# Mixture of experts on unscaled rows, routing vectors in PSUM, squares of the group norm on ScalarE

## The chip, the cores and the metric

The kernel runs on one core of a Trainium2 chip. TensorE multiplies matrices and transposes them by an identity, VectorE and GpSimd do elementwise work and reductions (GpSimd on SBUF alone), ScalarE applies functions with a scale and a bias, and SyncE issues the transfers. The time is the device time of one execution in microseconds.

## The reference

The input is x with 8 images of 64 channels by 64 x 64 pixels, in float32. The last stage, a recurrent layer, and the second attention are unchanged here. What matters is the first half:

```python
x = x + _L0_conv_ref(_ln_c(x), ...)          # attention with softmax over the pixels, then group norm in 8 groups
t = _to_tokens(x)                            # 8 x 4096 tokens of 64 values
t = t + _L0_ffn_ref(_ln_t(t), router_w, router_b, expert_w, expert_b)
...
def _L0_ffn_ref(x, router_w, router_b, expert_w, expert_b):
    router_probs = jax.nn.softmax(x @ router_w + router_b, axis=-1)      # 8 experts
    top_p, top_i = jax.lax.top_k(router_probs, 2)
    top_p = top_p / jnp.sum(top_p, axis=-1, keepdims=True)
    expert_out = jnp.einsum('bnd,edc->bnec', x, expert_w) + expert_b
    gathered = jnp.take_along_axis(expert_out, top_i[..., None], axis=2)
    return jnp.einsum('bnk,bnkc->bnc', top_p, gathered)
```

`_ln_t` takes a token's mean off and divides by its deviation. With two experts chosen, the gates are 1/(1+e) and e/(1+e), e being the exponential of the second logit less the first.

## The kernel before, in words

Two images share the 128 partitions, so the work is 4 pairs of images, cut into 32 chunks of 512 columns. Each stage is a block in which every engine has its own list of steps. `steps` writes the first steps out, then loops over four steps at a time, and writes out the rest; `chunk(k, u, d)` is the chunk that lies d steps ahead, so one step works on several chunks at once. All waits are semaphores set by hand, and each engine works in the order of its list.

`softmax_apply` adds the attention's result to Y: ScalarE scales a 128 x 128 matrix zw (L606), TensorE multiplies (L617) into one of two PSUM banks, VectorE adds (L626) and takes statistics (L630). `group_norm_factors` aggregates these (L656) and averages over the groups.

`experts` runs 8 steps ahead. Within a step:

- ScalarE applies the group norm as an affine function while it reorders the values (L874, four instructions), TensorE transposes them (L944), ScalarE copies them into xst (L853), GpSimd adds the input xin (L800), and SyncE stores xst to X.
- TensorE centres the rows and takes the routing logits in the same product (L201). ScalarE squares (L208), VectorE sums (L214), ScalarE gets the reciprocal deviation by a logarithm and an exponential (L218, L222), VectorE scales the centred rows (L228) and the logits (L233). TensorE transposes the scaled rows back (L929), ScalarE copies them to xs (L841), and SyncE spreads xs into dup, both halves twice.
- For two chunks at a time VectorE does the routing: `first` in one step (L1007 to L1024), `second` in the next (L1034 to L1049). ScalarE takes the exponential of all shifted logits (L884) and of the second maximum (L846). GpSimd forms the gates and splits them into bf16 parts (L805 to L820).
- TensorE transposes the gates (L956), ScalarE copies them to gT (L862). Eight products with a selection matrix spread them over the partitions: six into two banks for VectorE (L896), two into a third for GpSimd, which cannot read PSUM and gets them by a ScalarE copy (L904, L832). VectorE (L999) and GpSimd (L791) multiply them with dup, and four groups of expert products (L916) sum up in one bank, together with the bias (L950). VectorE adds that bank to X (L1071) at the start of the next step.

Around the experts stand the attention's first part and, behind them, the second attention, which starts with loads from X when all engines have reached its block.

Of the kernel before, what the change touches and what calls it, by code (L numbers as in the profile page):

```python
# [43 lines left out]
         ("EB", P), ("COPY0", 1), ("COPY1", 1), ("COPY2", 1)]  # L44
# [75 lines left out]
NormSide = namedtuple("NormSide", "cen sq xT ssum ln rstd")  # L120
NormParts = namedtuple("NormParts", "center square sums rstd scale logits")
# [63 lines left out]
def norm_parts(nc, m, s, side, eps):  # L185
# [7 lines left out]
    def rstd_of(par, n):  # L193
        return heads(tiles(side.rstd[par], 2), 1).to_broadcast([P, T, 2, n])

    def center(pe, i, xst):
        if after(i, 1):
            pe.wait_ge(s.norm, i)
            pe.wait_ge(s.lg, i)
# [16 lines left out]
    def rstd(act, i, par):  # L216
        act.wait_ge(s.ssum, i + 1)
        nc.scalar.activation(side.ln[par], side.ssum[par], ACT.Ln, scale=1.0 / C, bias=eps).then_inc(s.ln, 1)  # L218
        act.wait_ge(s.ln, i + 1)
        if after(i, 2):  # L220
            act.wait_ge(s.lg, i - 1)
        nc.scalar.activation(side.rstd[par], side.ln[par], ACT.Exp, scale=-0.5).then_inc(s.rstd, 1)  # L222
# [7 lines left out]
    def logits(dve, i, par, lg):  # L230
# [3 lines left out]
                                rstd_of(par, E), ALU.mult).then_inc(s.lg, 1)  # L234

    return NormParts(center=center, square=square, sums=sums, rstd=rstd, scale=scale, logits=logits)


# [353 lines left out]
def softmax_apply(nc, m, r):  # L592

    s = m.sems("z0", "zw", "z", "y")
    zw = [m.work[:, PAIRS * P + a * P:PAIRS * P + (a + 1) * P] for a in range(2)]
    zP = m.PS[0:2]
    r.st = m.keep(NCH * 6)

    with nc.Block() as block:
        @block.scalar  # L600
        def _(act):
            def step(k, u):
                i, two, _, _ = chunk(k, u, 0)
                if after(i, 2):
                    act.wait_ge(s.z, i - 1)
                nc.scalar.activation(zw[two], m.work[:, cols(pair_of(k, u, 0)[0], P)], ACT.Copy,  # L606
                                     scale=r.fq[:, cols(i, 1)]).then_inc(s.zw, 1)
            steps(act, 0, step)
# [12 lines left out]
        def _(dve):  # L621
            def step(k, u):
                i, two, _, _ = chunk(k, u, 1)
                if live(i):
                    dve.wait_ge(s.z, i + 1)
# [974 lines left out]
```

## Time and profile before

| | us |
|---|---|
| three timed runs | 851.33, 851.44, 848.73 |
| profiled execution | 851.57 |
| its span | 849.7 |
| TensorE busy | 731.1 (86%) |
| VectorE busy | 683.4 (80%) |
| ScalarE busy | 505.9 (60%) |
| GpSimd busy | 414.1 (49%) |

The span runs from the first to the last instruction that the profile shows. Busy time is the union of an engine's instructions; matmuls are pipelined, so their records overlap and a record is longer than the engine's slot for it. The distance between two starts gives the slot. A stretch's granted clock is TensorE's, 1.00 being 2.4 GHz and 0.50 being 1.2 GHz.

### The profile page before, as it was taken

What the parts mean: (1) busy time and instruction counts of PE and PEld (TensorE: products, weight loads), DVE (VectorE), ACT (ScalarE), POOL (GpSimd) and SP (SyncE); (2) the same over time, 40 slices, a digit from 0 to 9 for tenths busy, and PEclk for the clock granted to TensorE, in tenths of its full rate; (3) what the DMA queues carried; (4) which work ended last, traced back from release to release, by engine and by line L of the source; (5) the groups of instructions that cost most, each with busy time, mean ns of one, the idle gap of its engine ahead of it and who ended that gap; (6) DMA issues with size and microseconds to landing.
All of it is one profiled execution on the core that took longest, in us unless ns stands there. A gap on an engine that the chain in (4) does not pass through costs nothing. (4 is left out here: it accounts for less than half of the span.)

```text
span 849.7 us, 17837 instructions
## 1 busy us (share of the span) xinstructions
PE 731.1 (86%) x4266; PEld 410.9 (48%) x4266; DVE 683.4 (80%) x1937; ACT 505.9 (60%) x1116; POOL 414.1 (49%) x823
## 2 busy tenths in 40 slices
PE   6999994883489999999999997899996899986980
PEld 3666663222444334334334322677773455545870
DVE  4999996794358888989898875677775699987998
ACT  2666662234777787887787621366663255555990
POOL 3555550001256656666656662566551366660380
PEclk9999997895669999999999999799997899998995
DMA  4222110002344444444444320221210344430009
GB/s 140 72 67 74 62 38 1 1 0 99 113 125 111 115 123 111 113 123 111 112 123 109 88 51 25 88 76 74 76 61 1 141 171 173 176 133 0 1 24 373
DMA packets 40672, 78.00 MB, mean 92 GB/s; under 512 B 5424, under 2 KB 5552, under 8 KB 40496
## 3 DMA queue, kind: packets, MB, share of 16 engines
q1 hardware_dynamic: 40624, 77.46, 29.0%
q8 instruction: 19, 0.31, 0.1%
q14 instruction: 29, 0.24, 0.1%
HBM read 18.71 MB, written 16.78 MB: 42 GB/s over the span
## 5 line engine op out<-in xcount | busy, mean ns | idle before, releaser
L999 DVE TENSOR_TENSOR YA<-PS,YA 128x512 f32<-128x512 f32 x192 | 129.0, 675 | 13.1 <-PE PS L896 12.0
L916 PE MATMUL PS<-YA 128*64 128x512 f32 x512 | 138.4, 619 | 0.2 <-DVE YA L999 0.2
L791 POOL TENSOR_TENSOR YA<-YA 128x512 f32<-128x512 f32 x64 | 81.8, 1299 | 88.9 <-ACT YA L832 88.3
L874 ACT ACTIVATE YA<-YA,small 64x256 f32 (+1 forms) x128 | 106.9, 835 | 4.1 <-issue 1.5
L317 POOL TENSOR_TENSOR YA<-YA 128x512 f32<-128x512 f32 x64 | 66.8, 1044 | 58.6 <-DVE YA L304 31.1
L271 DVE BATCH_NORM_STATS2 YA<-PS 128x6 f32<-128x64 f32 x512 | 73.2, 216 | 25.4 <-PE PS L263 25.4
L800 POOL TENSOR_TENSOR YA<-YA 128x512 f32<-128x512 f32 x32 | 40.8, 1275 | 98.0 <-ACT YA L853 97.1
L896 PE MATMUL PS<-YA 128*128 128x512 bf16 x192 | 68.9, 389 | 9.0 <-DVE YA L999 7.6
L414 PE MATMUL PS<-YA,W 128*128 128x512 f32 (+1 forms) x128 | 67.2, 607 | 0.0
L308 ACT ACTIVATE YA<-YA,W 128x8 f32<-128x8 f32 x64 | 19.3, 301 | 73.2 <-POOL YA L291 73.2
L832 ACT COPY YA<-PS 128x512 f32<-128x512 f32 x64 | 37.5, 585 | 38.0 <-PE PS L916 35.3
L317 POOL TENSOR_TENSOR X<-X 128x512 f32<-128x512 f32 x32 | 33.4, 1044 | 46.8 <-DVE X L304 45.6
L896 PEld LDWEIGHTS PS<-YA 128*128 128x128 bf16 x192 | 16.1, 97 | 73.0 <-DVE YA L999 48.8
L1350 DVE TENSOR_SCALAR PS<-YA,small 128x256 f32 (+1 forms) x112 | 47.8, 485 | 1.4 <-ACT work L1359 0.6
L263 PE MATMUL PS<-W,YA 128*128 128x128 f32 x256 | 40.8, 285 | 8.0 <-DVE YA L304 4.4
L304 DVE TENSOR_TENSOR YA<-PS,YA 128x512 f32<-128x512 f32 x64 | 43.7, 683 | 4.3 <-POOL YA L285 2.3
L214 DVE TENSOR_REDUCE YA<-YA 128x8 f32<-128x512 f32 x32 | 21.8, 681 | 30.6 <-ACT YA L208 30.6
L449 ACT ACTIVATE X<-PS,small 128x512 f32<-128x512 f32 x32 | 22.0, 687 | 39.6 <-DVE small L500 39.6
L263 PEld LDWEIGHTS PS<-W,YA 128*128 128x128 f32 x256 | 31.6, 147 | 28.8 <-issue 22.7
L201 PE MATMUL PS<-W,YA 128*128 128x144 f32 x256 | 42.6, 315 | 2.1 <-POOL YA L800 2.1
L271 DVE BATCH_NORM_STATS2 X<-PS 128x6 f32<-128x64 f32 x256 | 36.6, 216 | 9.0 <-PE PS L263 9.0
L1071 DVE TENSOR_TENSOR X<-X,PS 128x512 f32 (+1 forms) x32 | 22.0, 688 | 24.9 <-PE PS L916 24.9
(199 smaller groups left out, 1790.3 us busy)
## 6 DMA issues: line engine op xcount, KB each, us to landing
X<-YA SPq DMA_DIRECT2D x64, 256.0 KB, 2.3
YA<-YA SPq DMA_DIRECT2D x128, 128.0 KB, 2.4
X<-x_dram SPq DMA_DIRECT2D x32, 256.0 KB, 2.8
YA<-x_dram SPq DMA_DIRECT2D x32, 256.0 KB, 2.8
YA<-X SPq DMA_DIRECT2D x32, 256.0 KB, 2.3
x_scratch<-YA SPq DMA_DIRECT2D x32, 256.0 KB, 2.2
out_dram<-X SPq DMA_DIRECT2D x16, 512.0 KB, 5.0
W<-wpk_dram SPq DMA_DIRECT2D x1, 1032.0 KB, 6.3
```

Of the source, the lines that this page charges most:

```text
L201: mm = nc.tensor.matmul(centered(P + 2 * E)[:, t, :], xst[:, t * P:(t + 1) * P], both, start=True, stop=True)
L263: mm = nc.tensor.transpose(side.tok[par][:, t * P:(t + 1) * P], xst[:, t * P:(t + 1) * P], m.w("I"))
L271: ins = nc.vector.bn_stats(side.st[par][:, 6 * g:6 * (g + 1)], side.tok[par][:, g * C:(g + 1) * C])
L304: nc.vector.tensor_tensor(views(side.xT[four]), views(side.tok[par][:, :]), mean, ALU.subtract).then_inc(s.cent, 1)
L317: nc.gpsimd.tensor_tensor(views(side.xT[four]), views(side.xT[four]), groups(side.rstd[par]), ALU.mult).then_inc(s.norm, 1)
L414: nc.tensor.matmul(qP[:, :], wq, xs_at(i, two), start=True, stop=True).then_inc(s.q, 1)
L791: nc.gpsimd.tensor_tensor(xg[q], xg[q], dup[four][q % 2], ALU.mult).then_inc(s.xgp, 1)
L874: ins = nc.scalar.activation(tst[two][odd * C:(odd + 1) * C, :].rearrange("p (r h c) -> p c r h", h=2, c=C)[:, :, :, h], Yr[q, cols(a, C), ...
L896: nc.tensor.matmul(gbP[q % 2][:, :], sel[:, q * P:(q + 1) * P], gT[two], start=True, stop=True).then_inc(s.bcd, 1)
L916: mm = nc.tensor.matmul(moP[h * C:(h + 1) * C, :], mw("WE")[:, e * C:(e + 1) * C], xg[2 * e + h], start=False, stop=(e == E // 2 - 1), ski ...
L999: nc.vector.tensor_tensor(xg[q], gbP[q % 2][:, :], dup[four][q % 2], ALU.mult).then_inc(s.xgd, 1)
L1350: nc.vector.tensor_scalar(as_column(bank[h][par]), column(Ws, h, j), r.ba, None, ALU.mult).then_inc(u[h], 1)
```

## The change

It has five parts.

1. *Experts on raw rows.* The rows that the experts get are neither centred nor scaled. The centring is multiplied into the expert weights once (CEN times WE, a product of 256 columns and a VectorE copy in the preparation), and the scale goes into the gates. The scaling (before L228), the transposes back (before L929), the copy xs (before L841) and the buffers xT and xs are gone. dup is loaded from xst, which has four buffers instead of two; rstd has four too.
2. *Bias.* It must not get the scaled gates, so both scaled and plain gates are transposed, three parts of each kind in a row of 6 x 16, and the bias takes two products (ebp, ebq) instead of one.
3. *Gates.* The exponential of all shifted logits is gone. GpSimd multiplies the first choice by 1/(1+e) and the second by e/(1+e), then by the deviation: nine operations instead of seven, and they wait for the end of `second`, not for its fifth operation.
4. *PSUM.* The logits, the remainder `left` and mw1 move from SBUF into bank 5, which only VectorE uses. The gate products for VectorE keep two banks (2 and 4), those for GpSimd bank 6; the transposed gates share bank 3 with the transposes of the affine result.
5. *Squares of the group norm by ScalarE.* In `softmax_apply` VectorE adds and sums in one instruction, GpSimd scales zw and makes the negative mean, ScalarE squares with the mean as bias and sums. The factors are formed from these in small operations.

The order within a step changes too.

```diff
@@ norm_parts
     def center(pe, i, xst):
         if after(i, 1):
-            pe.wait_ge(s.norm, i)
             pe.wait_ge(s.lg, i)
...
-    def scale(dve, i, par):
-        dve.wait_ge(s.rstd, i + 1)
-        if after(i, 2):
-            dve.wait_ge(s.xsp, i - 1)
-        nc.vector.tensor_tensor(heads(tiles(side.xT[par])), heads(centered()), rstd_of(par, C), ALU.mult).then_inc(s.norm, 1)
@@ softmax_apply
+        @block.gpsimd
+        def _(pool):
+            nc.gpsimd.memset(part, -1.0 / CH).then_inc(s.part, 1)
+            pool.wait_ge(s.part, 1)
+
+            def step(k, u):
+                i, two, _, _ = chunk(k, u, 2)
+                if live(i):
+                    if after(i, 2):
+                        pool.wait_ge(s.z, i - 1)
+                    nc.gpsimd.tensor_tensor(zw[two], m.work[:, cols(pair_of(k, u, 2)[0], P)],
+                                            r.fq[:, cols(i, 1)].to_broadcast([P, P]), ALU.mult).then_inc(s.zw, 1)
+                i, _, _, _ = chunk(k, u, 0)
+                if live(i):
+                    pool.wait_ge(s.y, i + 1)
+                    nc.gpsimd.tensor_tensor(r.nmean[:, cols(i, 1)], total[:, cols(i, 1)], part, ALU.mult).then_inc(s.mean, 1)
+            steps(pool, 4, step)
...
-                    nc.vector.tensor_tensor(m.Y[:, cols(i)], m.Y[:, cols(i)], zP[two][:, :], ALU.add).then_inc(s.y, 1)
...
-                    nc.vector.bn_stats(r.st[:, cols(i, 6)], m.Y[:, cols(i)])
-            steps(dve, 4, step)
+                i, two, _, _ = chunk(k, u, 0)
+                dve.wait_ge(s.z, i + 1)
+                nc.vector.scalar_tensor_tensor(m.Y[:, cols(i)], zP[two][:, :], 1.0, m.Y[:, cols(i)], ALU.mult, ALU.add,
+                                               accum_out=total[:, cols(i, 1)]).then_inc(s.y, 1)
...
+                nc.scalar.activation(sqP[two][:, :], m.Y[:, cols(i)], ACT.Square, bias=r.nmean[:, cols(i, 1)],
+                                     accum_out=r.m2[:, cols(i, 1)]).then_inc(s.sq, 1)
@@ group_norm_factors, VectorE
-            for a in range(PAIRS):
-                link(dve, nc.vector.bn_aggr(mvv[:, a, :], st[:, a, :, :]))
+            link(dve, nc.vector.tensor_reduce(means, by_pair(r.nmean), AX.X, ALU.add))
+            link(dve, nc.vector.tensor_scalar(means, means, -1.0 / PER, None, ALU.mult))
+            link(dve, nc.vector.tensor_tensor(by_pair(sq), by_pair(r.nmean), spread(means, PER), ALU.add))
+            link(dve, nc.vector.tensor_tensor(sq, sq, sq, ALU.mult))
+            link(dve, nc.vector.scalar_tensor_tensor(sq, r.m2, 1.0 / CH, sq, ALU.mult, ALU.add))
+            link(dve, nc.vector.tensor_reduce(v, by_pair(sq), AX.X, ALU.add))
             dve.wait_ge(s.p, 1)
...
@@ experts, buffers
+    routed = Carver(m.PS[5])
+    lg = [routed(n) for _ in range(2)]
+    left, mw1 = routed(n), routed(G)
...
+    gtP = turnP[:, 0:256].bitcast(BF16)
+    gbD, gbG = [m.PS[2], m.PS[4]], m.PS[6]
@@ experts, GpSimd
             def step(k, u):
                 weigh(k, u, ND)
-                weigh(k, u, ND + 1)
...
+                    nc.gpsimd.tensor_tensor(xst[four], xst[four], xin[two], ALU.add).then_inc(s.xa, 1)
+                weigh(k, u, ND + 1)
...
+                    pool.wait_ge(s.next, LINKS * (pair + 1))
+                    nc.gpsimd.tensor_tensor(er, e2, rec, ALU.mult).then_inc(s.g, 1)
+                    nc.gpsimd.tensor_tensor(e3(gate1), e3(oh1), spread(rec, E), ALU.mult).then_inc(s.g, 1)
...
+                    nc.gpsimd.tensor_tensor(e3(gate2), e3(oh2), spread(er, E), ALU.mult).then_inc(s.g, 1)
...
+                    nc.gpsimd.tensor_tensor(gates[:, n:3 * n].rearrange("p (c f) -> p c f", c=2),
+                                            gate1.unsqueeze(1).to_broadcast([P, 2, n]),
+                                            gate2.unsqueeze(1).to_broadcast([P, 2, n]), ALU.add).then_inc(s.g, 1)
...
+                    nc.gpsimd.tensor_tensor(e3(gates[:, 0:n]), e3(gates[:, n:2 * n]), spread(factor, E),
+                                            ALU.mult).then_inc(s.g, 1)
...
+                    nc.gpsimd.tensor_tensor(part(0, 3), copies(gates, 3), zeros(3), ALU.add).then_inc(s.g, 1)
...
+                    nc.gpsimd.tensor_tensor(copies(rest, 2), copies(gates, 2), part(0, 2), ALU.subtract).then_inc(s.g, 1)
+                    nc.gpsimd.tensor_tensor(part(1, 3), copies(gates, 3), part(0, 3), ALU.subtract).then_inc(s.g, 1)
...
+                    nc.gpsimd.tensor_tensor(part(2, 2), copies(rest, 2), part(1, 2), ALU.subtract).then_inc(s.g, 1)
@@ experts, ScalarE (affine is one of the four instructions of before L874)
             def step(k, u):
                 gates_out(k, u, ND)
...
+                affine(k, u, 0)
...
+                    norm.square(act, i)
...
+                affine(k, u, 1)
+                affine(k, u, 2)
+                affine(k, u, 3)
@@ experts, TensorE
                 i, two, _, _ = chunk(k, u, 7)
                 if live(i):
-                    pe.wait_ge(s.t, i + 1)
-                    if after(i, 2):
-                        pe.wait_ge(s.xs, i - 1)
+                    pe.wait_ge(s.t, 4 * (i + 1))
+                    if after(i, 6):
+                        pe.wait_ge(s.gt, i - 5)
...
                     nc.tensor.matmul(moP[:, :], ebp, gT[two], start=True, stop=False, skip_group_check=True)
+                    nc.tensor.matmul(moP[:, :], ebq, gT[two], start=False, stop=False, skip_group_check=True)
```

On TensorE a whole step stands in a row as follows before, from the first thing behind the last expert products. L896 are gate products for VectorE, L904 for GpSimd, L916 expert products.

```order
L929 MATMUL PS<-W,YA 128x128 x4
L896 MATMUL PS<-YA 128x512
L904 MATMUL PS<-YA 128x512
L201 MATMUL PS<-W,YA 128x144 x4
L896 MATMUL PS<-YA 128x512
L944 MATMUL PS<-W,YA 128x128 x4
L950 MATMUL PS<-YA 128x512
L956 MATMUL PS<-YA,work 128x128 x4
L916 MATMUL PS<-YA 64x512 x2
L896 MATMUL PS<-YA 128x512 x2
L916 MATMUL PS<-YA 64x512 x2
```

The same place after the change (L919, L927 and L939 are the three kinds, L200 centres, L958 transposes the affine result, L965 and L966 are the bias, L978 transposes the gates):

```order
L919 MATMUL PS<-YA 128x512
L200 MATMUL PS<-W,YA 128x144 x4
L927 MATMUL PS<-YA 128x512
L958 MATMUL PS<-W,YA 128x128 x4
L919 MATMUL PS<-YA 128x512
L965 MATMUL PS<-YA 128x512
L966 MATMUL PS<-YA 128x512
L919 MATMUL PS<-YA 128x512 x2
L978 MATMUL PS<-YA,work 128x128 x4
L939 MATMUL PS<-YA 64x512 x4
```

The transposes back are gone, the bias has two products, and gate products 4 and 5 stand ahead of all expert products instead of between the first and the second group.

On VectorE, from the addition to X on, in a step with `second`, before (L999 multiplies a gate bank with dup, L1034 to L1049 are `second`):

```order
L1071 TENSOR_TENSOR X<-X,PS 128x512
L1038 TENSOR_TENSOR work<-work,YA 128x128
L999 TENSOR_TENSOR YA<-PS,YA 128x512
L1040 TENSOR_REDUCE YA<-work 128x16
L999 TENSOR_TENSOR YA<-PS,YA 128x512
L1042 TENSOR_TENSOR work<-work,YA 128x128
L214 TENSOR_REDUCE YA<-YA 128x8
```

And after, in a step with `first` (L1033 to L1048; L1025 multiplies, L213 sums the squares, L226 scales the logits):

```order
L1093 TENSOR_TENSOR X<-X,PS 128x512
L1033 TENSOR_TENSOR PS<-PS,YA 128x128
L1025 TENSOR_TENSOR YA<-PS,YA 128x512
L1035 TENSOR_REDUCE YA<-PS 128x16
L1025 TENSOR_TENSOR YA<-PS,YA 128x512
L213 TENSOR_REDUCE YA<-YA 128x8
L1025 TENSOR_TENSOR YA<-PS,YA 128x512 x2
L1037 TENSOR_TENSOR PS<-PS,YA 128x128
L1041 SCALAR_TENSOR_TENSOR work<-PS,YA 128x128
L226 TENSOR_TENSOR PS<-PS,YA 128x64
L1044 TENSOR_REDUCE PS<-work 128x16
```

The addition to X is now the first of a step, the first two multiplications of the next chunk close it, and the routing's vectors are read from PSUM.

## Rows read from the trace of the kernel before

**Rows 1.** Busy time by stretch: us, PE, PEld, DVE, ACT, POOL, PEclk, DMA share, GB/s.

```profile
151.00:193.00 42.00, 36.65 (x64) 10.27 (x64) 38.53 (x65) 12.51 (x32) 0.00 (x0) 0.95 0.00 0
198.00:255.00 57.00, 33.76 (x134) 23.08 (x134) 25.90 (x69) 41.61 (x70) 19.23 (x23) 0.63 0.37 111
255.00:482.00 227.00, 219.93 (x1127) 93.56 (x1125) 199.54 (x425) 178.03 (x321) 147.35 (x160) 1.00 0.43 114
```

**Rows 2.** Timeline, VectorE's additions to X (start, duration in us, idle time before).

```profile
255.26 0.69 DVE L1071 TENSOR_TENSOR X<-X,PS 128x512 f32<-128x512 f32 x1 [0.30 <-PE PS L916]
...
482.57 0.69 DVE L1071 TENSOR_TENSOR X<-X,PS 128x512 f32<-128x512 f32 x1 [0.52 <-PE PS L916]
...
527.10 0.69 DVE L1071 TENSOR_TENSOR X<-X,PS 128x512 f32<-128x512 f32 x1 [2.04 <-PE PS L916]
```

**Rows 3.** Timeline of TensorE in one step; last, the waits from 291 to 471.

```profile
345.81 0.66 PE L929 MATMUL PS<-W,YA 128*128 128x128 f32 x4
346.31 0.38 PE L896 MATMUL PS<-YA 128*128 128x512 bf16 x1
...
348.43 0.38 PE L950 MATMUL PS<-YA 128*128 128x512 bf16 x1
348.65 0.39 PE L956 MATMUL PS<-YA,work 128*128 128x128 bf16 x4
...
352.34 0.39 PE L896 MATMUL PS<-YA 128*128 128x512 bf16 x1 [0.41 <-DVE YA L999]
...
PE PS L896 <- DVE YA L999: 6.2, 20, 0.4
```

**Rows 4.** Applying the attention and the rows that price its new operations.

```profile
164.97 0.69 DVE L630 BATCH_NORM_STATS2 small<-YA  x1
166.16 0.69 DVE L630 BATCH_NORM_STATS2 small<-YA  x1
...
60.93 1.02 PE L404 MATMUL PS<-YA,W 128*128 x2
61.79 1.02 PE L414 MATMUL PS<-YA,W 128*128 x2
...
L1265 DVE SCALAR_TENSOR_TENSOR YA<-PS,W,X 128x512 f32<-128x512 f32 x32 | 23.5, 735 | 4.5 <-PE PS L1190 4.0 <-DMA x_scratch<-YA 0.4
...
192.76 1.59 DVE L656 BATCH_NORM_AGGREGATE small<-small 128x2 f32<-128x48 f32 x4 [0.32 <-PEq L599]
```

**Rows 5.** Single lines of VectorE: duration in ns, minimum, median, maximum.

```profile
L1013 DVE TENSOR_TENSOR work<-work,YA x16: 284/1136/1289, 220.1 to 491.5; 128x128 f32<-128x128 f32 x16
L1009 DVE TENSOR_REDUCE YA<-work x16: 268/270/286, 219.8 to 490.3; 128x16 f32<-128x128 f32 x16
L233 DVE TENSOR_TENSOR work<-PS,YA x32: 204/208/215, 211.7 to 488.6; 128x64 f32<-128x64 f32 x32
L999 DVE TENSOR_TENSOR YA<-PS,YA x192: 620/678/693, 241.2 to 524.4; 128x512 f32<-128x512 f32 x192
```

**Rows 6.** Groups of GpSimd in the gates: busy us, mean ns.

```profile
L811 POOL TENSOR_TENSOR YA<-YA 128x128 f32<-128x128 f32 x16 | 6.4, 402 | 3.3 <-POOL YA L808 1.7 <-DVE YA L1049 1.3
L815 POOL TENSOR_TENSOR work<-YA 128x384 bf16<-128x384 f32 x16 | 16.7, 1041 | 1.3
```

**Rows 7.** Timeline of the fill, one turn from xst copy to xst copy.

```profile
215.07 1.09 PE L944 MATMUL PS<-W,YA 128*128 128x128 f32 x4 [0.76 <-ACT YA L841]
216.19 0.59 ACT L853 COPY YA<-PS 128x512 f32<-128x512 f32 x1 [1.27 <-PE PS L944]
216.86 1.27 POOL L800 TENSOR_TENSOR YA<-YA 128x512 f32<-128x512 f32 x1 [6.23 <-ACT YA L853]
...
220.26 2.13 PE L201 MATMUL PS<-W,YA 128*128 128x144 f32 x8
...
223.32 0.59 ACT L853 COPY YA<-PS 128x512 f32<-128x512 f32 x1 [0.88 <-PE PS L944]
```

More of the change, by code:

```diff
@@ L117 @@
     pass
[L120 to L121 removed]
+NormSide = namedtuple("NormSide", "cen sq ssum ln rstd")
+NormParts = namedtuple("NormParts", "center square sums rstd logits")
 class Memory:
@@ L592, in softmax_apply @@
 def softmax_apply(nc, m, r):
-    s = m.sems("z0", "zw", "z", "y")
+    s = m.sems("z0", "part", "zw", "z", "y", "mean", "sq")
     zw = [m.work[:, PAIRS * P + a * P:PAIRS * P + (a + 1) * P] for a in range(2)]
     zP = m.PS[0:2]
+    sqP = m.PS[2:4]
     r.st = m.keep(NCH * 6)
+    part = m.keep(1)
+    total, r.nmean, r.m2 = [r.st[:, a * NCH:(a + 1) * NCH] for a in range(3)]
     with nc.Block() as block:
-        @block.scalar
-        def _(act):
+        @block.gpsimd
+        def _(pool):
+            nc.gpsimd.memset(part, -1.0 / CH).then_inc(s.part, 1)
+            pool.wait_ge(s.part, 1)
             def step(k, u):
[L603 to L608, printed above, removed]
+                i, two, _, _ = chunk(k, u, 2)
[9 more added lines that the diff above has]
+            steps(pool, 4, step)
         @block.tensor
@@ L763, in step @@
                     sp.dma_start(xin[two], x_chunk(x, k, u, 8)).then_inc((s.xin0, s.xin1)[two], 16)
-                i, two, four, _ = chunk(k, u, 4)
+                i, _, four, _ = chunk(k, u, 4)
                 if live(i):
@@ L794, in step @@
                 weigh(k, u, ND)
-                weigh(k, u, ND + 1)
-                i, two, _, half = chunk(k, u, 7)
+                i, two, four, half = chunk(k, u, 7)
                 if live(i):
@@ L845, in step @@
                     act.wait_ge(s.next, LINKS * pair + 1)
-                    nc.scalar.activation(e2, mx2, ACT.Exp).then_inc(s.ex, 1)
-                i, two, _, _ = chunk(k, u, 7)
+                    if after(i, 2):
+                        act.wait_ge(s.g, SPLITS * (pair - 1) + 1)
+                    nc.scalar.activation(e2, mx2, ACT.Exp).then_inc(s.e2, 1)
+                i, two, four, pair = chunk(k, u, 6)
                 if live(i):
-                    act.wait_ge(s.gn, i + 1)
-                    if after(i, 2):
-                        act.wait_ge(s.cen, i - 1)
-                        act.wait_ge((s.xb0, s.xb1)[two], 16 * chunk(k, u, 7)[3])
-                    nc.scalar.copy(xst[two], turnP[:, :]).then_inc(s.te, 1)
-                i, _, _, _ = chunk(k, u, 6)
-                if live(i):
-                    norm.square(act, i)
+                    norm.rstd(act, i, two, four, (s.g, SPLITS * (pair - 2) + 5))
                 i, two, _, _ = chunk(k, u, 2)
@@ L903, in gates_pool @@
                         pe.wait_ge(s.gcp, 2 * i + q - ND)
-                    nc.tensor.matmul(gbP[2][:, :], sel[:, q * P:(q + 1) * P], gT[two], start=True,
+                    nc.tensor.matmul(gbG[:, :], sel[:, q * P:(q + 1) * P], gT[two], start=True,
                                      stop=True).then_inc(s.bcp, 1)
@@ L1023, in first @@
                 elif j == 6:
-                    ins = nc.vector.scalar_tensor_tensor(oh2, oh1, -3.0e38, dd, ALU.mult, ALU.add)
+                    ins = nc.vector.scalar_tensor_tensor(left, oh1, -3.0e38, lg, ALU.mult, ALU.add)
                 ins.then_inc(s.best, 1)
@@ L1053, in route @@
                 if is_odd(u, 5):
-                    i, _, _, pair = chunk(k, u, 5)
+                    i, _, four, pair = chunk(k, u, 5)
                     if live(i):
-                        first(pair, i, j)
+                        first(pair, i, lg[four // 2], j)
                 else:
@@ L1583, in layout @@
         "SEL": sel.reshape(3 * 2 * E, -1), "EB": eb.reshape(P, P),
-        **{f"COPY{n}": (copy == n).astype(np.float32).reshape(P, 1) for n in range(3)}})
+        **{n: v.astype(np.float32).reshape(P, 1) for n, v in rows.items()}})
     return wpk, mpk
```

298 lines of the change are left out of this document (144 added, 154 removed).

## The prediction

> **What bounds the kernel now.** I first read the busy time of each engine in stretches, since the 80 to 86% of the whole span are an average over stages with different limits [rows 1]. Four stretches matter: applying the attention (151 to 193 us), filling the pipeline of the experts (198 to 255), its even part (255 to 482), and its end (482 to 529). In the first, VectorE works 38.5 of 42 us. In the fill nobody is full: ScalarE is busiest with 41.6 of 57 us and TensorE's granted clock is 0.63. In the even part TensorE is busy 219.9 of 227 us (97%) and VectorE 199.5 (88%).
>
> Next come the additions to X, one for each chunk and each at the end of a step [rows 2]: from 255.26 to 482.57 lie 25 steps, 9.09 us each. From there to 527.10 lie 6 of 7.42 us.
>
> What a step holds on TensorE is in its order in time [rows 3]. The transposes of the scaled rows take 0.50 us until the next instruction starts (345.81 to 346.31). A bf16 product over 512 columns takes 0.22 (348.43 to 348.65). TensorE waits for VectorE's product before one gate product (0.41). The table of waits has this stall in all 20 steps from 291 to 471, 6.2 us, 0.31 a step, to which I add the 0.17 by which the record of the product before it outlasts its slot (0.39 less 0.22). So 9.09 us are about 8.6 of work and 0.48 of stall. VectorE's 199.5 us are 8.0 a step: it is the second limit, not the first.
>
> **The change, part by part.** The profiled execution took 851.57 us, its span 849.7, the three timed runs 851.33 in the median. I sum against 851.57 and take off 0.24 at the end.
>
> *Applying the attention.* Before, VectorE adds and then takes statistics: 1.19 us a chunk (164.97 to 166.16 [rows 4]). Now one scalar_tensor_tensor adds and sums, GpSimd scales zw and makes the mean, ScalarE squares. Limits of the new chunk: TensorE 0.86 (60.93 to 61.79); VectorE 0.74 (the row of a scalar_tensor_tensor with a PSUM operand) and an unknown output of the sum, 0 to 0.2 (the smallest VectorE operation of [rows 5] takes 0.21). The round over two PSUM banks is product 1.02, handover 0.05, addition 0.74, output 0 to 0.2, handover 0.05: 1.86 to 2.06 for two chunks. The loop's register instructions come on top; GpSimd's two operations in series with it (0.40 from [rows 6] and at most as much) bound it above at about 1.2. I take 1.06: 0.13 x 32 = 4.2. The end of the stage stays alike: a last square and a mean stand for the last statistics. **-4 us** (-8 to +1).
>
> The Trainium skill (VectorE: DVE Perf Modes, "Two Vector instructions with no wait between them") says that an op that also writes out its accumulator is two instructions. No VectorE row here shows one. By it the output has a price of its own and the stage would give nearer to 3 than 4 us.
>
> *Factors of the group norm.* TensorE waits for four aggregations, 1.59 us [rows 4]. Now it waits for two small operations (about 0.45) and four more run partly beside its product. **-0.7 us** (-1.2 to +0.3).
>
> *Preparation.* VectorE's list of linked operations grows from 13 to 16, with the centred expert weights at its end; the row of 128 columns is 0.28 [rows 5], so about 1.1 us until TensorE's first transposes. That is inside the next sum.
>
> *Fill of the experts.* From one xst copy on ScalarE to the next it takes 7.13 us now (216.19 to 223.32 [rows 7]), because the affine work, the xs copy and both halves of the norm stand in one line. In the new order a quarter of the affine work stands ahead of the square, and xs is gone. What is late next is the ring copy 0.59, addition 1.27, centring 2.13, transposes 1.09 and four handovers of 0.03 to 0.08: 5.3 us. Four such steps give 7.3, the preparation takes 1.1. Then the first pair's gates end on GpSimd about 4 us earlier than now and block its next addition, and in the last step before the first X the missing transposes (1.1 at this clock) and the ScalarE copy that no longer waits behind the whole affine give the rest, the second bias product taking 0.4 back. **-7 us** (-3 to -10).
>
> *Even part.* TensorE loses 0.50 and gains the bias product of 0.22: 8.6 - 0.28 = 8.33 of work. VectorE loses the scaling (a slot of 0.6) and, if GpSimd no longer holds its small operations, at least 0.4 us a step by one of them: the subtraction of the maximum takes 0.28 in the fill and 1.14 in the median against a busy GpSimd, while a reduction, which reads one tensor, never passes 0.29 [rows 5]. That is not on the path. What is late next is the pair of gate banks. Between gate product 3 and gate product 5 now stand only itself, two bias products and product 4, 4 x 0.22 = 0.88 us; product 5 needs VectorE's third multiplication out of its bank: 0.39 + 0.05 + 0.68 + 0.05 = 1.17, and up to 0.25 more by the loop's register instructions. Stall 0.3 to 0.55; with 0.4 the step is 8.7. **25 x 0.39 = -10 us** (-18 with no stall at all, 0 if a ring below decides).
>
> *The gates on GpSimd* are the step's other new edge. They start after the whole second half of the routing, not after its fifth operation; nine operations instead of seven; and the next step's multiplication, the addition that centring awaits and the second multiplication are queued behind them. By rows of 0.40 for 128 and 1.04 for 384 elements [rows 6]: four small ones (0.4, the first perhaps 0.2), three of 256 (0.72), two of 384 (1.04), and up to 0.5 for the waits between them, in all 5.6 to 6.4 us; I take 6.0. When they start: TensorE opens the step with gate product 2, centring, a product for GpSimd and the transposes, 0.22 + 1.07 + 0.22 + 0.55 (half the fill's durations [rows 7] at twice the clock) = 2.0 us. Behind gate product 3 VectorE's third multiplication can start at 2.5. From there VectorE has four large operations in slots of 0.6 (half of 1.19 [rows 4]) and six small ones of 0.2: the routing ends at 6.0 of the odd step and the gates at 12.0. Their transposes have the slot behind gate product 5, 2.0 + 0.88 + 0.22 + 0.4 = 3.5 us into the next step, that is 12.2. The cover is 0.2 us. If it is gone each microsecond counts once per pair.
>
> The new bank's place costs VectorE nothing by the rows: 64 elements from PSUM take 0.21, 512 take 0.68, so 128 take 0.28, the same as the reduction from SBUF [rows 5]. The Trainium skill (VectorE: DVE Perf Modes, "The TRN2 errata — SBUF-src ops pay a fixed extra latency per instruction") has a fixed part of 120 cycles with a PSUM source against 58 from SBUF; by that the five routing operations behind the third multiplication end 0.3 us later, more than the cover, and the even part would be near 8.75 a step. This trace disagrees with it, and the sum goes by the rows.
>
> *End of the experts.* Without centring there is little between the products. The bias product costs 0.22, and gate product 3 now stands behind the one that waits for ScalarE's copy, which brings the stall of the bank with it: 0.4 a step over five steps. **+2 us** (0 to +3).
>
> Sum: -4 - 0.7 - 7 - 10 + 2 = -19.7. 851.57 - 19.7 - 0.24 = 831.6, called 832.
>
> **The rivals.** *A, GpSimd's chain uses up the gain of the loop.* In a pair of steps the ring is: routing ends 6.0, gates G, then multiplication, addition, multiplication (3 x 1.28, their shape in the row of the addition [rows 7]), and the last expert product 1.1. With G = 6.0 that is 16.9 us against TensorE's 17.4. G = 7.2 makes 18.1, nearly the 18.2 of now; the loop then gives 1 to 2 us and the total is 851.3 - 9.7 - 1 = about 841. The same comes out if the small operations in PSUM are still held up by GpSimd (the change not doing what it says): the routing ends about 1 us later. For it speaks how close the two rings are; against it that every price of G is from a row.
>
> *B, no stall is left.* If VectorE's third multiplication is in time, the step is 8.33 and the time 832 - 9 = 823. Against it stands the round of 1.17 in 0.88 us.
>
> *C, slower: the same GpSimd ring as the bound.* Its point of decision: the 12 pairs must lose the 10 us that the rest gives, 0.8 a pair, so the ring has to reach 19.0 and G 8.1 us. With all nine operations at the row of 384 elements G is 9.9, the ring 20.8, and 12 x 2.6 - 9.7 = +21.5: 873 us. Against it: four of the nine have 16 or 128 elements, which [rows 6] put at 0.40.
>
> **How the numbers follow.** Forecast 0.66, A 0.18, B 0.10, C 0.06. The forecast's own range is 827 to 838. The range that should hold 8 in 10 reaches to both sides: 822 to 845. A measurement of this kernel tells 0.3% (2.6 us) from no change. Faster than that are the forecast, B and most of A; same is the tail of A, 0.05; slower C, 0.05; faster 0.90.
>
> **What would show it.** Additions to X 8.6 to 8.8 us apart in the loop, with a wait of TensorE for VectorE's multiplication once a step; the first of them 11 to 12 us earlier than 255.26; VectorE's busy share there below 80%, its subtraction of the maximum near 0.3 us; additions in the attention 1.0 to 1.1 apart; gates on GpSimd 5.6 to 6.4 us long. If TensorE waits for GpSimd (transposes of the gates, centring or the last expert products) once a pair, A or C has it. The forecast is wrong if the loop's step stays above 9.0, or if the fill is not shorter by at least 3 us.

## The result, and the profile after

| | before | after |
|---|---|---|
| median of four timed runs, us | 850.58 | 825.61 |
| lowest and highest, us | 848.73, 851.44 | 823.76, 827.62 |
| span of the profiled execution, us | 849.7 | 822.0 |
| VectorE busy, us | 683.4 | 631.8 |
| TensorE busy, us | 731.1 | 698.4 |
| GpSimd busy, us | 414.1 | 447.6 |

The changed kernel takes 0.971 of the time before, 95% interval 0.9678 to 0.9741: 25 us less, where 20 had been forecast. The profiled executions differ by 27.7 us in their spans: the one of the changed kernel is the fastest of its four runs (823.76 us), so the table by stage below shows some 2.7 us more than the medians do. The busy time by stretch of the changed kernel answers to [rows 1] (us, TensorE's matmuls, its weight loads, VectorE, ScalarE, GpSimd, granted clock, DMA share, GB/s):

```profile
151.00:191.00 40.00, 35.62 (x64) 10.13 (x64) 22.37 (x64) 25.88 (x64) 18.08 (x63) 0.97 0.00 1
196.00:243.00 47.00, 29.19 (x119) 20.65 (x121) 22.04 (x65) 38.62 (x64) 18.71 (x23) 0.61 0.45 134
243.00:454.00 211.00, 196.27 (x1027) 88.42 (x1048) 169.56 (x400) 160.83 (x283) 160.68 (x188) 1.00 0.46 122
```

TensorE is busy 93% of the even part instead of 97%, VectorE 80% instead of 88%. Some matmul records are missing (1027 beside 1048 weight loads), so the gaps of 0.16 us below that end with "issue" are no waits. VectorE's additions to X answer to [rows 2]:

```profile
242.76 0.69 DVE L1093 TENSOR_TENSOR X<-X,PS 128x512 f32<-128x512 f32 x1 [0.92 <-PE PS L939]
...
454.44 0.69 DVE L1093 TENSOR_TENSOR X<-X,PS 128x512 f32<-128x512 f32 x1 [0.96 <-PE PS L939]
...
499.71 0.69 DVE L1093 TENSOR_TENSOR X<-X,PS 128x512 f32<-128x512 f32 x1 [2.83 <-PE PS L939]
```

From 242.76 to 454.44 lie 25 steps of 8.47 us (before 9.09), and then 6 of 7.55 (before 7.42). The spans' difference by stage, from such marks in both traces:

| stage | before, us | after, us | difference | forecast |
|---|---|---|---|---|
| application of the attention, up to the first operation of the factors | 192.76 | 191.56 | -1.2 | -4 |
| factors, up to the first affine instruction | 5.39 | 4.39 | -1.0 | -0.7 |
| from there to the first addition to X | 57.11 | 46.81 | -10.3 | -7 |
| 25 steps of the even part | 227.3 | 211.7 | -15.6 | -10 |
| 6 last steps | 44.5 | 45.3 | +0.7 | +2 |
| the rest | 322.6 | 322.3 | -0.3 | 0 |

Not every row is equally firm. Six of the experiments below leave the application of the attention as it is, and in their traces it ends between 191.78 and 193.29 us, against 191.56 here; part of the -1.2 is chance. *four_banks*, *squares_undone* and *affine_behind* leave TensorE's and VectorE's lists in the experts as they are, and their 25 steps take 211.5 to 211.6 us, against 211.7 here; the loop's rows can be told to 0.2 us.

Two steps of TensorE, the first with `second` and the next with `first`, answer to [rows 3] (start, duration, instruction, in brackets the idle time before it). An fp32 product of the experts or of the centring is recorded twice, so L939 x8 are four expert products, which is two of the four groups, and L200 x8 are the four centrings of a step:

```profile
299.95 1.94 PE L939 MATMUL PS<-YA 128*64 128x512 f32 x8
301.82 0.39 PE L919 MATMUL PS<-YA 128*128 128x512 bf16 x1
302.05 1.15 PE L200 MATMUL PS<-W,YA 128*128 128x144 f32 x8
...
304.33 0.91 PE L919 MATMUL PS<-YA 128*128 128x512 bf16 x2
305.08 0.39 PE L978 MATMUL PS<-YA,work 128*128 128x128 bf16 x4
305.39 1.94 PE L939 MATMUL PS<-YA 128*64 128x512 f32 x8
...
310.11 1.15 PE L200 MATMUL PS<-W,YA 128*128 128x144 f32 x8 [0.16 <-issue]
...
312.39 0.91 PE L919 MATMUL PS<-YA 128*128 128x512 bf16 x2
313.95 0.40 PE L978 MATMUL PS<-YA,work 128*128 128x128 bf16 x4 [0.65 <-POOL work L848]
...
319.00 0.29 PE L200 MATMUL PS<-W,YA 128*128 128x144 f32 x1
```

From centring to centring (L200) it is 8.06 and 8.89 us. In both steps gate products 4 and 5 take 0.75 or more where two of them have 0.44 (2 x 0.22): 0.31 is the wait for a bank, of which the table of waits shows only a part. In the second step the transposes of the gates wait besides, for GpSimd's last subtraction. The table of TensorE's waits from 276 to 437 us, 19 steps:

```profile
PE PS L978 <- POOL work L848: 6.3, 10, 0.7
PE PS L919 <- DVE YA L1025: 1.8, 5, 0.4
```

The gates' chain on GpSimd begins behind VectorE's reciprocal and ends with L848:

```profile
307.77 0.25 DVE L1075 RECIPROCAL YA<-YA 128x16 f32<-128x16 f32 x1
...
308.10 0.22 POOL L829 TENSOR_TENSOR YA<-YA 128x16 f32<-128x16 f32 x1 [0.81 <-DVE YA L1075]
...
313.23 0.67 POOL L848 TENSOR_TENSOR work<-YA,work 128x256 bf16<-128x256 f32 x1
```

It takes 5.8 us. The routing ends at 308.02, 6.2 behind gate product 2, which opens that step (301.82). One turn of the fill answers to [rows 7]:

```profile
217.85 0.59 ACT L888 COPY YA<-PS 128x512 f32<-128x512 f32 x1 [0.23 <-PE PS L958]
218.51 1.27 POOL L823 TENSOR_TENSOR YA<-YA 128x512 f32<-128x512 f32 x1 [3.90 <-ACT YA L888]
219.83 2.29 PE L200 MATMUL PS<-W,YA 128*128 128x144 f32 x8 [2.02 <-POOL YA L823]
221.91 1.06 PE L958 MATMUL PS<-W,YA 128*128 128x128 f32 x4
...
223.01 0.59 ACT L888 COPY YA<-PS 128x512 f32<-128x512 f32 x1 [0.26 <-PE PS L958]
```

Copy, addition, centring and transposes now follow one another without a gap: 5.16 us a turn.

### The profile page after: what moved, and what is told of

It reads as the page before. It is cut to its first block and busy times, and to the rows that moved or that the text cites. A ratio compares the mean times of both kernels' runs of the same rounds, so it can differ in the third digit from the quotient of the medians.

```text
span 822.0 us, 17735 instructions
## 1 busy us (share of the span) xinstructions
PE 698.4 (85%) x4145; PEld 403.3 (49%) x4172; DVE 631.8 (77%) x1910; ACT 497.6 (61%) x1100; POOL 447.6 (54%) x920
## 5 line engine op out<-in xcount | busy, mean ns | idle before, releaser
L1025 DVE TENSOR_TENSOR YA<-PS,YA 128x512 f32<-128x512 f32 x192 | 125.5, 683 | 24.0 <-PE PS L919 17.2
L939 PE MATMUL PS<-YA 128*64 128x512 f32 x512 | 123.8, 605 | 0.0
L919 PE MATMUL PS<-YA 128*128 128x512 bf16 x171 | 62.4, 387 | 8.5 <-DVE YA L1025 2.9
L939 PEld LDWEIGHTS PS<-YA 128*64 128x64 f32 x512 | 31.1, 136 | 53.8 <-issue 39.9
L919 PEld LDWEIGHTS PS<-YA 128*128 128x128 bf16 x192 | 16.0, 97 | 76.5 <-DVE YA L1025 55.1
L200 PE MATMUL PS<-W,YA 128*128 128x144 f32 x256 | 43.2, 318 | 11.1 <-POOL YA L823 10.2
L200 PEld LDWEIGHTS PS<-W,YA 128*128 128x128 f32 x256 | 41.1, 217 | 12.9 <-POOL YA L823 12.2
L297 DVE TENSOR_TENSOR YA<-PS,YA 128x512 f32<-128x512 f32 x64 | 43.6, 681 | 4.2 <-POOL YA L278 2.3
L256 PEld LDWEIGHTS PS<-W,YA 128*128 128x128 f32 x256 | 31.2, 146 | 28.8 <-issue 22.4
```

The source lines that it names most:

```text
L200: mm = nc.tensor.matmul(centered(P + 2 * E)[:, t, :], xst[:, t * P:(t + 1) * P], both, start=True, stop=True)
L256: mm = nc.tensor.transpose(side.tok[par][:, t * P:(t + 1) * P], xst[:, t * P:(t + 1) * P], m.w("I"))
L919: nc.tensor.matmul(gbD[q % 2][:, :], sel[:, q * P:(q + 1) * P], gT[two], start=True, stop=True).then_inc(s.bcd, 1)
L939: mm = nc.tensor.matmul(moP[h * C:(h + 1) * C, :], mw("WE")[:, e * C:(e + 1) * C], xg[2 * e + h], start=False, stop=(e == E // 2 - 1), ski ...
L1025: nc.vector.tensor_tensor(xg[q], gbD[q % 2][:, :], dup[four][q % 2], ALU.mult).then_inc(s.xgd, 1)
```

## The experiments

A *block* is a row of expert products with no other product between them; a *cut* makes two blocks of one. The theory after the result: the even part gained more than forecast because the old order cut the expert products into four blocks a step and the new one into two, and each block costs TensorE time of its own; a part of that is eaten by the wait for GpSimd's gates. Each kernel changes one thing in the changed kernel (825.61 us), unless said otherwise. Medians and intervals come with each; the kernel before ran beside them on the same chip (850.99, 850.93 and 850.17 us in the three series). A step is given as the mean of the 19 from 276 to 437 us or their like in each trace; the changed kernel has 8.48 there, and 8.47 over all 25. Its own interval is 5 us wide and overlaps with those of gate_between_products, gate_product_3_first, affine_behind and squares_undone, so differences of 2 or 3 us in the time are not shown by the times alone; there the stretch in the trace decides.

**Is a block of expert products dearer when it is cut?** Before the change, each step had four blocks of one group (two products, four records), the last two of them here:

```profile
352.66 1.08 PE L916 MATMUL PS<-YA 128*64 128x512 f32 x4
353.67 0.39 PE L904 MATMUL PS<-YA 128*128 128x512 bf16 x1
353.99 1.08 PE L916 MATMUL PS<-YA 128*64 128x512 f32 x4
355.00 0.66 PE L929 MATMUL PS<-W,YA 128*128 128x128 f32 x4
```

Each holds 1.01 us until the next instruction starts. After the change, two groups in a row hold 1.87 (299.95 to 301.82 above). Experiment *gate_between_products* cuts the second one.

```diff
-                gates_pool(k, u, 2, ND)
                 multiply(k, u, 2)
+                gates_pool(k, u, 2, ND)
                 multiply(k, u, 3)
```

> The changed kernel, with GpSimd's gate product 6 between the third and the fourth group of expert products, as before, instead of ahead of both. Theory: each separate block of expert products costs TensorE about 0.17 us of slot beside its own work (a switch in and out), so three blocks instead of two cost 0.17 in each step that TensorE bounds, less in those where it waits for GpSimd: +2 to +5.5 us. Rival: the slots got shorter only because the stalls went, and the place of one gate product is worth nothing: 0, within 1 us.

828.31 us, ratio to before 0.9728 (0.9711 to 0.9744): +2.7. The step is 8.60 instead of 8.48. TensorE in it:

```profile
300.94 0.60 PE L919 MATMUL PS<-YA 128*128 128x512 bf16 x2
301.47 1.08 PE L939 MATMUL PS<-YA 128*64 128x512 f32 x4
302.49 0.39 PE L927 MATMUL PS<-YA 128*128 128x512 bf16 x1
302.80 1.08 PE L939 MATMUL PS<-YA 128*64 128x512 f32 x4
303.82 0.39 PE L919 MATMUL PS<-YA 128*128 128x512 bf16 x1
```

Two blocks of one group hold 1.02 us each, 0.17 more together than one block of two groups, and the slot of the bf16 product ahead of a block is 0.31 (302.49 to 302.80) where it is 0.22 elsewhere: 0.26 us for one cut. The step without a wait for GpSimd grows from 8.06 to 8.32; in the other the wait shrinks by as much (3.7 us in ten waits instead of 6.3). So 0.12 a step is left. All 25 steps together take 3.1 us more. Of the six last steps three take 0.25 to 0.27 more each, the other three nothing.

Here a gate product was moved, which has a bank to wait for. *bias_between_products* cuts with a product that waits for nothing.

```diff
-                    nc.tensor.matmul(moP[:, :], ebq, gT[two], start=False, stop=False, skip_group_check=True)
...
                 multiply(k, u, 2)
+                    nc.tensor.matmul(moP[:, :], ebq, gT[two], start=False, stop=False, skip_group_check=True)
                 multiply(k, u, 3)
```

> The changed kernel with the second product of the bias moved from its place ahead of gate products 4 and 5 to between the third and the fourth pair of expert products. No wait, bank or amount of work changes; the expert products stand in three blocks instead of two. Theory (an extra block costs TensorE some 0.26 us of its own): the even steps grow by 0.26; in the odd ones the transposes of the gates start 0.22 earlier into the same wait for GpSimd, which hides nothing of the block since it stands behind them. Step 8.47 to 8.6 or 8.73, total +3 to +7 us, 829 to 832. Rival (what gate_between_products lost came from where a gate product met its bank, not from the cut): no change, 825 to 826, step 8.47.

831.97 us, ratio 0.9788 (0.9773 to 0.9803): +6.4. Step 8.70, the last steps 7.86 instead of 7.55 in the mean. The rival's "no change" falls. TensorE's waits in the same stretch, and the cut block:

```profile
PE PS L919 <- DVE YA L1027: 5.0, 14, 0.4
PE PS L977 <- POOL work L848: 4.4, 8, 0.9
```

```profile
302.58 1.08 PE L939 MATMUL PS<-YA 128*64 128x512 f32 x4
303.60 0.39 PE L987 MATMUL PS<-YA 128*128 128x512 bf16 x1
303.92 1.08 PE L939 MATMUL PS<-YA 128*64 128x512 f32 x4
304.93 0.39 PE L919 MATMUL PS<-YA 128*128 128x512 bf16 x1
```

One part was not foreseen: gate product 5 comes 0.22 earlier and meets its bank earlier (5.0 us of waits instead of 1.8). The bias product had covered a part of that stall. So the time of this run shows the cut and the stall together: a step without a wait for GpSimd takes 8.54 us instead of 8.06, that is 0.48 more, and of the six last steps four take 0.47 or 0.48 more and two nothing. The slots tell the two apart. The two blocks with the bias product between them hold 2.35 us (302.58 to 304.93), where one block and a bias product elsewhere hold 1.87 + 0.22 = 2.09: 0.26 for the cut, as in gate_between_products. The other 0.22 is the cover that is gone. gate_between_products is the cleaner of the two for the price in the time.

**What was the PSUM bank worth?** *routing_in_sbuf* puts the routing's vectors back into SBUF.

```diff
-    routed = Carver(m.PS[5])
+    routed = cut
```

> The changed kernel with the routing's vectors (logits, remainder, mw1) in SBUF again. Theory: VectorE's operations with two SBUF inputs are held by GpSimd again (about 1.1 us instead of 0.3), the routing ends 1 us or more later, the gates start later and TensorE waits for them in every second step: +10 to +16 us, the wait for the gates' last operation 1.5 us or more each. Rival: VectorE has the time to spare (80% busy) and its operations are off the path: +0 to +3 us.

836.66 us, ratio 0.9829 (0.9812 to 0.9845): +11.0. The product with the priorities (L1064), ns minimum, median and maximum, in SBUF and then, in the changed kernel, in PSUM:

```profile
L1064 DVE TENSOR_TENSOR YA<-YA x16: 274/939/1037, 224.6 to 487.0; 128x128 f32<-128x128 f32 x16
```

```profile
L1064 DVE TENSOR_TENSOR PS<-PS,YA x16: 286/288/290, 223.4 to 474.2; 128x128 f32<-128x128 f32 x16
```

And TensorE's wait for the gates, 11.1 us instead of 6.3:

```profile
PE PS L978 <- POOL work L848: 11.1, 9, 1.4
```

Step 8.90. Without the bank, the longer routing would have taken more than half of the loop's 15.6 us: the 25 steps take 9.7 more.

**How much is left in the wait for the gates?** *routing_earlier* only reorders VectorE's list: the routing's operation 2 (L1037 and L1064) stands ahead of gate product 3's multiplication, and the scaling of the logits behind the routing.

```diff
                 route(k, u, 1)
+                route(k, u, 2)
                 weigh(k, u, 1, 3)
...
-                route(k, u, 2)
                 route(k, u, 3)
+                route(k, u, 4)
+                route(k, u, 5)
+                route(k, u, 6)
...
                     norm.logits(dve, i, four, lg[four // 2][:, two * n // 2:(two + 1) * n // 2])
-                route(k, u, 4)
-                route(k, u, 5)
-                route(k, u, 6)
```

> The changed kernel; on VectorE one operation of the routing moves into the idle time before the third multiplication, and the logits' scaling behind the routing, so that the routing ends about 0.4 us earlier. Nothing is removed. Theory of the GpSimd ring: a pair of steps gets shorter by 0.4 us, TensorE's wait for the gates falls from 0.65 to about 0.3 us: -4 to -6 us. Rival (TensorE's slots alone bound the loop): 0, within 1 us.

820.59 us, ratio 0.9638 (0.962 to 0.9656): -5.0, as expected. The step is 8.31, and the wait is halved:

```profile
PE PS L978 <- POOL work L848: 3.1, 10, 0.3
```

*gate_product_3_first* moves gate product 3 from behind the transposes of the affine result to the place ahead of them, so that VectorE gets it earlier.

```diff
                 gates_pool(k, u, 1, ND + 1)
+                gates_dve(k, u, 1, 3)
...
                     mm.then_inc(s.gn, 1)
-                gates_dve(k, u, 1, 3)
```

> The changed kernel; on TensorE gate product 3 stands ahead of the transposes of the affine result instead of behind them. The round over the two gate banks then has 0.44 us more, and the stall of 0.31 us in front of gate product 5 should go in every step. Theory (two edges: TensorE's slots 8.06 us in odd steps, and a GpSimd ring of routing end 6.2, gates 5.8 and 4.9 us to the step's end, 16.95 a pair): the stall moves to the wait for the gates, only the routing's earlier end (0.2 to 0.3 us a pair) is kept: -2 to -4 us. Rival (the bank stall is worth what it lasts): 32 x 0.31 = -9 to -10 us.

823.35 us, ratio 0.9679 (0.9663 to 0.9695): -2.3, step 8.40, 2.3 us in the 25 steps: the small gain that the theory gave, and not the large one of its rival. The stall at the bank has gone from the table of waits, while the wait for GpSimd has grown:

```profile
PE PS L978 <- POOL work L848: 8.5, 10, 0.9
```

What one wait gives, the next one takes: TensorE arrives earlier at gates that are hardly earlier.

**The stage in front.** *four_banks* gives the application of the attention four PSUM banks and four buffers zw, with the scaling three chunks ahead.

```diff
-    zP = m.PS[0:2]
-    sqP = m.PS[2:4]
+    zP = m.PS[0:4]
+    sqP = m.PS[4:6]
...
```

> The changed kernel; in the attention's application four PSUM banks and four zw buffers instead of two, GpSimd's scaling three chunks ahead instead of two. Theory: the new chunk of 1.15 us is the round of product, addition and the waits between over two banks, with GpSimd in series; with the ring loosened it falls to 0.87 to 0.95, TensorE's own 0.86: -6 to -9 us. Rival: register instructions of GpSimd or VectorE in the loop set it: no more than -2.

816.29 us, ratio 0.9585 (0.9568 to 0.9601): -9.3. Its trace has 7.2 less in this stage (184.40 us at its end instead of 191.56) and 0.9 more in the factors behind it, and the experts' step stays at 8.47. The additions, first of the changed kernel, then with four banks:

```profile
156.34 0.69 DVE L630 SCALAR_TENSOR_TENSOR YA<-PS,YA 128x512 f32<-128x512 f32 x1 [0.42 <-PE PS L622]
...
189.05 0.69 DVE L630 SCALAR_TENSOR_TENSOR YA<-PS,YA 128x512 f32 x1 [0.65 <-PE PS L622]
```

```profile
157.32 0.69 DVE L630 SCALAR_TENSOR_TENSOR YA<-PS,YA 128x512 f32<-128x512 f32 x1 [0.16 <-PE PS L622]
...
181.90 0.69 DVE L630 SCALAR_TENSOR_TENSOR YA<-PS,YA 128x512 f32 x1 [0.16 <-PE PS L622]
```

28 periods lie between the rows of each: 1.17 us, and 0.88 with four banks, which is TensorE's 0.86 of [rows 4]. The ring over two banks was the bound, not one of the engines. The edit loosens three things together, the banks, the buffers zw and GpSimd's lead, and in the changed kernel's trace TensorE waits both for VectorE's addition (0.9 us in 3 waits from 155 to 190) and for GpSimd's scaling (0.2 in one); which of the three sets the 1.17 is not shown.

*squares_undone* takes the fifth part back.

```diff
-                nc.vector.scalar_tensor_tensor(m.Y[:, cols(i)], zP[two][:, :], 1.0, m.Y[:, cols(i)], ALU.mult, ALU.add,
-                                               accum_out=total[:, cols(i, 1)]).then_inc(s.y, 1)
...
+                    nc.vector.tensor_tensor(m.Y[:, cols(i)], m.Y[:, cols(i)], zP[two][:, :], ALU.add).then_inc(s.y, 1)
...
+                    nc.vector.bn_stats(r.st[:, cols(i, 6)], m.Y[:, cols(i)])
```

> The changed kernel with the attention's application and the group norm's factors as before (VectorE adds and takes statistics). The stage accounting of the two profiles says that part 5 brought 0.8 us in the stage and 1.0 in the factors: +1.5 to +2 us against the changed kernel, 827.5. If my own term of 4.7 us held and something else in the run ate it, +4 to +5, 830.

826.3 us, ratio 0.9702 (0.9686 to 0.9719), a difference of +0.7 that these runs cannot tell from none, where +1.5 to +2 was expected. The profiled executions differ by 3.0 in their spans, and by 1.8 up to the first affine instruction (197.76 us instead of 195.95), but affine_behind, which leaves both of these stages alone, has 197.68 there. The row of the factors is firm: they take 5.39 us against 4.39 or 4.40 in the seven traces that have the new ones behind two banks, so they bring 1.0. With two banks, a gain by the squares on ScalarE in the application itself is not shown.

**The fill.** *affine_behind* puts the first of the four affine instructions on ScalarE back behind the norm.

```diff
                 gates_out(k, u, ND)
-                affine(k, u, 0)
...
+                affine(k, u, 0)
                 affine(k, u, 1)
```

> The changed kernel with all four affine operations of ScalarE at the end of its step, as before, instead of one ahead of the square. In the fill ScalarE's line (xst copy 0.59, norm 0.55, affine 3.4, then TensorE's transposes 1.1) is 5.6 us against the 5.16 of now, and in the last step of the fill the copy of GpSimd's gates waits for the whole affine again. Theory (most of the fill's gain came from the dropped scaling, transposes and xs copy; the split is worth little): +2 to +5 us, all of it ahead of the first X. Rival (the split made the gain): the fill's turns go back to 6.5 us or more, +8 to +10.

828.12 us, ratio 0.9736 (0.972 to 0.9752): +2.5. The stretch from the first affine instruction to the first addition to X takes 48.64 us instead of 46.81, 1.8 more, and a turn of the fill 5.65 instead of 5.16 (209.26 to 231.86 us in four turns), as the theory's 5.6. That part of the order is a small share of the fill's gain.

**Together.** *all_three_edits* has the edits of four_banks, routing_earlier and gate_product_3_first.

> The changed kernel with the four banks in the attention's application, gate product 3 first, and the routing earlier. Theory: the pair of steps falls to 16.95 - 0.7 = 16.2 us, 8.1 a step, TensorE's own slots being 7.75: -9 us in the experts and -9.3 in the attention: 825.6 - 18 = 807, and not below 803.

813.33 us, ratio 0.956 (0.9541 to 0.958). This missed: 12.3 us below the changed kernel, and only 3.0 below four_banks, where routing_earlier alone had given 5.0. Its step is 8.40, that of gate_product_3_first, and not 8.31. So gate_product_3_first, good by itself, undoes a part of routing_earlier; how, these runs do not show. *banks_and_routing* leaves it out and keeps the edits of four_banks and routing_earlier.

> The changed kernel with two of the three edits of all_three_edits: four banks in the application of the attention, and the second exponential's operation earlier in VectorE's list; gate product 3 stands where the changed kernel has it. Theory: gate product 3 first was worth 2.3 us only while the gates came late, and with the gates earlier it costs 0.1 us a step (all_three_edits had a step of 8.40, routing_earlier 8.31). So the two edits add up: 9.3 + 5.0 = 14.3 us below the changed kernel, some 811.3 us, a step of 8.30, and faster than all_three_edits by about 2 us. Rival: the gains do not add because both end in the same wait; then it stands with all_three_edits within 0.5 us (813.3), with a step near 8.40.

811.3 us in five rounds (810.6 to 813.52), ratio 0.9546 (0.9531 to 0.956), step 8.30. It is 14.3 us below the changed kernel, the two gains added up, and the fastest version of this study. The medians of the last two differ by 2.0 us; their intervals overlap, and the steps (8.30 and 8.40) are the better sign: the 25 take 207.3 and 209.3 us.

## Why the prediction was right, and where it missed

The time (832 forecast, 825.61 measured) lies in the range of 822 to 845, but 1.4 us below the forecast's own 827 to 838. The direction and the order of the gains were right. Three of the signs that it named came otherwise: the additions to X are 8.47 us apart and not 8.6 to 8.8, those in the attention 1.17 and not 1.0 to 1.1, and TensorE waits for GpSimd once a pair, which it had given to A or C. So the total is right in part by luck. Its steps:

- **Application, -4 forecast, -1.2 measured: the term was mis-sized.** The limits named were right, and the ring over two banks is the bound, as four_banks shows. But 1.06 us a chunk was chosen from 0.93 to 1.2, and the trace has 1.17. The new operations themselves cost no more than was said: 0.69 for the addition (0.74 said) and 0.08 for its sum's output (0 to 0.2 said), which starts before the addition's record ends and outlasts it by 0.01. Of the round (2.34 us for two chunks) product, addition, output and two handovers explain 1.02 + 0.69 + 0.01 + 0.10 = 1.82. The other 0.52 is in no row of the ring, and I leave open which part of it is the loop's register instructions (VectorE's sequencer has a row of 93 ns for them in 28 of the 32 chunks) and which part GpSimd's scaling. The rows of one addition (start, duration, instruction):

```profile
153.06 0.69 DVE L630 SCALAR_TENSOR_TENSOR YA<-PS,YA 128x512 f32<-128x512 f32 x1 [3.25 <-PE PS L622]
...
153.68 0.08 DVE L630 DVE_READ_ACCUMULATOR YA<-PS,YA 128x1 f32 x1
```

  The Trainium skill (VectorE: DVE Perf Modes, "Two Vector instructions with no wait between them") had said that this output is an instruction of its own. The trace agrees; all 32 take 81 to 85 ns.
- **Factors, -0.7 and -1.0: right.**
- **Preparation, +1.1: right.** The first copy into xst comes 6.36 us behind the first affine instruction instead of 5.32.
- **Fill, -7 and -10.3: right mechanism, too small.** The turn was forecast at 5.3 and is 5.16; the four turns of before were not 7.13 each but 7.35 in the mean (208.69 to 238.08 from copy to copy), so they gave 8.75 us and not 7.3 (29.39 less 4 x 5.16). The last two intervals before the first addition to X, 10.33 and 6.85 us before and 8.47 and 6.12 after, gave 2.6 more, where I had counted 0.8. Of these 2.6 about 1 us is chance: four_banks and squares_undone, with the same fill, have 9.44 and 9.49 where this trace has 8.47.
- **Even part, -10 and -15.6: the step "8.6 - 0.28 = 8.33 of work" failed.** It counted instructions removed and added, but not that the new order joins the expert products: it put the cuts at nothing without a reason. Work after is 8.06 less the stall of 0.31, that is 7.75; before it was 8.61. Of the difference of 0.86, 0.28 was forecast, and two cuts less are 2 x 0.26 = 0.52, by the price of gate_between_products. The remaining 0.06 are slots that I cannot tell apart. The order's rows ahead of the prediction show the join (L916 in four blocks, then L939 in two), and the slot ahead of a block stood in the trace of before (353.67 to 353.99, 0.32).
- **The bank's stall, 0.4 forecast, 0.31 found: right.**
- **The gates: the numbers right, the cover gone.** G is 5.8 (6.0 forecast), and the routing ends 6.2 into the step (6.0 forecast, where its own terms, 2.5 + 4 x 0.6 + 6 x 0.2, give 6.1). So the gates end at 12.1 of the pair (12.0 forecast), which was to be 0.2 or less ahead of their transposes in steps of 8.7. TensorE's steps are shorter, so it now waits in every second one, 0.8 us by the difference of 8.89 and 8.06. This takes back 0.4 a step of the 0.52 that the joined products give. routing_earlier shows that it is really on the path. It is rival A's chain on GpSimd that sets the loop, behind a TensorE that is faster than A had thought. A's sum for its ring was 16.9 us a pair at G = 6.0, and the measured pair is 16.95 (8.06 + 8.89), but TensorE is held at the gates' transposes (6.2, 5.8, and 4.9 from there to the step's end) and not at the last expert product. What was wrong in that comparison is TensorE's own 17.4, which is 16.1 without the wait (2 x 8.06), so A's price of 841 did not come about. Nor did B: its total of 823 came close, but the bank's stall was still there.
- **Small operations in PSUM at their SBUF price: right.** 288 ns, against 274 for the same operation in SBUF when nothing holds it. The Trainium skill (VectorE: DVE Perf Modes, "The TRN2 errata — SBUF-src ops pay a fixed extra latency per instruction") puts 62 cycles between a source in PSUM and one in SBUF; the measurement, with one input of two in PSUM, decides, and it has 14 ns.
- **End, +2 and +0.7: right in sign, too large.** The two expert blocks that are fewer count here too, which the forecast did not have.

Two misses of opposite sign (application 3 too much, fill and loop 9 too little) partly cancelled in the total, and the stages of the two traces add up to 27.7 us, 2.7 more than the medians differ by.

## What to carry to other kernels

When an order of instructions is changed, count not only what is removed and added on the bounding engine but also which instructions become neighbours: here a cut through a block of expert products (0.26 us) cost as much as a bf16 product (0.22). Price a stage of short rounds by its ring over the buffers, with a trial of twice the buffers, before moving work between its engines. After a gain on the bounding engine, walk to the next wait at once; edits that each shorten the same wait need not add.

## What the runs showed of the hardware

- Two fp32 expert products with weights of 64 columns over 512 elements (four records) hold 1.02 us, four in a row 1.87, and the bf16 product ahead of such a block has a slot of 0.31 instead of 0.22. Ahead of the fp32 centring, whose weights have 128 columns, it is 0.23 (301.82 to 302.05). So it goes with the expert products' form, not with fp32 as such; whether with the 64 columns or with the two halves of the bank's partitions that the products write in turn, no run here tells.
- A VectorE operation of 128 elements with both inputs in SBUF takes 0.94 us in the median beside a busy GpSimd and 0.27 at the least; with one input and the output in PSUM it takes 0.29 all 16 times (L1064). The Trainium skill (SBUF — State Buffer, "SBUF: two separate sides") says that a VectorE operation with two SBUF inputs and a GpSimd operation that reads SBUF exclude each other for the whole instruction. The trace agrees: the spread of 0.27 to 1.04 us is gone with the operands in PSUM.
- The output of a sum on ScalarE is an instruction too, and a longer one, 0.19 us against VectorE's 0.08 (L641 and L630).
